# A graph layer on Trainium2: eight gathered blocks to a list in place of nine, four pack buffers in place of three

## The chip, the cores and the metric

One core of one Trainium2 chip runs the whole kernel in one launch. The metric is device time in microseconds (us). The kernel before was run three times, and the median counts.

## The reference, cut to what matters

412,500 edges (`src`, `dst`, weight), sorted by `dst`, join 12,500 nodes of 128 features.

```
combined = concat([x[src] * w, x[dst]], axis=1)
h        = relu(combined @ W1 + b1)
messages = h @ W2 + b2
out      = zeros.at[dst].add(messages)
return layernorm(x + out)
```

The kernel multiplies early: `A = x @ W1[:128]` and `B = x @ W1[128:] + b1` are made once per node, so that an edge needs `relu(w * A[src] + B[dst])`, summed by `dst`, and W2 is applied to the sums.

## The kernel before, in words

**Two ways to reach A[src].** Most edges go by *blocks* of 1024 (8 tiles of 128). For each tile GpSimd issues one indirect DMA that gathers 128 rows of A (`gather`, L838 to L850) into `rows`, a ring of 8 blocks. For a block, SyncE loads weights, positions and a window of 64 rows of B (`load_meta`, `load_at`, `load_window`); ScalarE spreads the positions to one-hots (`spread_one_hots`, L953); TensorE spreads B (`spread_window`, L1661); VectorE forms `w * A + B` in eight instructions (`pre_hidden`, L1201); ScalarE applies relu (`hidden`, L979); TensorE sums the edges (`sum_edges`, L1680); ScalarE copies the sums out (`copy_sums`, L969 and L972); TensorE applies W2 (`messages`, L1688, L1689); VectorE adds to the sums of all nodes (`add_sums`, L1211).

The remaining edges go by *lists* of 3840 (30 tiles), without GpSimd. A list is first sorted by source on VectorE and TensorE in six slices (`find_digits`, `find_places`, `ranks_before`, `place_loads`), one beside each of the first six blocks of a body, and its slots are stored to DRAM (`store_slots`). In the next body the list is consumed: the whole table A, cut in three bf16 parts, is read in 13 *packs* of 768 KB (the last is smaller) and multiplied by one-hots on TensorE. One pack is one step: ScalarE loads it (`load_pack`, L1018 to L1031), spreads and copies (`spread_slots` L997, L1002; `copy_b` L1010; `hidden_slots` L1016); TensorE gathers and scatters (`gather_a` L1742, `gather_b` L1755, `scatter_slots` L1766); VectorE spreads and adds (`spread_kinds` L1386, `hot_slots` L1394, `add_slots` L1404).

**Bodies.** `main_stretch` (L538) writes the order out by hand, one body after another, the same on every engine. Body k has about nine blocks, counts (sorts) list k, consumes list k-1 and, in its first two blocks, finishes list k-2: `sum_list` (L1420) copies what the scatters summed, `finish_list` (L1775, L1776) applies W2, `add_list` (L1433) adds. There are 32 bodies, 30 lists and 291 blocks; body 0 consumes nothing (it splits A in its three parts, 25 groups of four chunks, beside its ten blocks), and body 31 has blocks alone. `steps_in` (L529) deals the steps to the blocks of a body:

```
spread_out = ((-2, -1, 0), (1,), (2, 3), (4,), (5, 6), (7,), (8, 9), (10, 11), (12, 13))
```

**Order on ScalarE within block i** (L1043 to L1075): `copy_sums` of the block before; `hidden`; in the last block of a body, `load_pack` of the first three packs of the next list; the first of the block's steps; the spreading of a finished list's count (L1066); `spread_one_hots` of two blocks ahead; the other steps. A step begins with `load_pack` of the pack three steps ahead. The packs have three buffers; a load waits until TensorE has gathered from the buffer's last pack (`a_gathered`), and goes out on ScalarE's own DMA queue, so that ScalarE's next instruction stands behind it. SyncE loads the rows of slots of the next list in the same last block (`open_list`, L665), after its loads for three blocks ahead, and stores the slots in block 6. `general` (L829) runs only when some edge fits neither way; with these inputs it doesn't run.

Of the kernel before, what the change touches and what calls it, by code (L numbers as in the profile page):

```python
# [22 lines left out]

BODY = 9
LIST_TILES = 30
# [4 lines left out]
PREP_STEPS = 19  # L30
SPARE = 9728

# [51 lines left out]
def gnn_kernel(nc, x, src, dst, edge_weight, W1, b1, W2, b2, out):  # L84
# [11 lines left out]
    while True:  # L96
        LISTS = BODIES - 2
        STD = -(-(E - LISTS * LIST) // BLOCK)
        if STD <= BODIES * BODY + BODY // 2:
            break  # L100
        BODIES += 1
    SIZES = [BODY] * BODIES
    for n in range(abs(STD - BODIES * BODY)):
        SIZES[(n * (BODIES - 1)) % BODIES] += 1 if STD > BODIES * BODY else -1
    STARTS = [sum(SIZES[0:k]) for k in range(BODIES)]
    assert sum(SIZES) == STD and min(SIZES) >= 8
# [26 lines left out]
    with ExitStack() as ctx:  # L133
# [6 lines left out]
        def sem(name):  # L140
            return ctx.enter_context(nc.semaphore(name))
# [99 lines left out]

        a_pack = in_list_room(3 * 12 * D).bitcast(BF16).rearrange("p (r c k d) -> p r c k d", r=3, c=8, k=3)
        slot_row = in_list_room(4 * 512).bitcast(BF16).rearrange("p (r a e) -> p r a e", r=4, a=2)
# [137 lines left out]
        row_loaded = [sem(f"row_loaded{i}") for i in range(4)]  # L381
        pack_loaded = [sem(f"pack_loaded{i}") for i in range(3)]
        b_list_loaded = sem("b_list_loaded")
# [25 lines left out]
        tile_step = sem("tile_step")  # L409
        a_landed = sem("a_landed")  # L410
        b_landed = sem("b_landed")
        dst_turned = sem("dst_turned")
# [101 lines left out]
        def of_list(k, d, per, n):  # L514

            return k * per + (d * per - per + n)
# [12 lines left out]
        def steps_in(k, i):  # L529

            spread_out = ((-2, -1, 0), (1,), (2, 3), (4,), (5, 6), (7,), (8, 9), (10, 11), (12, 13))
            if not 0 < k <= LISTS or i >= len(spread_out):
                return []
            return spread_out[i]
# [258 lines left out]
        def _(pool):  # L795
# [56 lines left out]
            def general():  # L852
# [8 lines left out]
                with pool.Fori(0, EDGE_TILES) as t:  # L861
                    pool.wait_ge(tile_step, TILE_STEPS * t + 4)
                    pool.sem_inc(go, 1)
                    nc.gpsimd.indirect_dma_start(
                        out=a_rows, out_offset=None, in_=A_tab,
                        in_offset=bass.IndirectOffsetOnAxis(ap=index_now[:, 0:1], axis=0)).then_inc(a_landed, DMA)
                    nc.gpsimd.indirect_dma_start(
                        out=b_thirds, out_offset=None, in_=B_tab,
                        in_offset=bass.IndirectOffsetOnAxis(ap=index_now[:, 1:2], axis=0)).then_inc(b_landed, DMA)
                    pool.wait_ge(tile_step, TILE_STEPS * t + INDEX_STEP)  # L870
                    pool.sem_inc(go, 1)
                    nc.gpsimd.indirect_dma_start(
                        out=sum_old, out_offset=None, in_=sum_tab,
                        in_offset=bass.IndirectOffsetOnAxis(ap=index_now[:, 2:3], axis=0),
                    ).then_inc(old_landed, DMA)
                    pool.wait_ge(tile_step, TILE_STEPS * t + TILE_STEPS)
                    pool.sem_inc(go, 1)
                    nc.gpsimd.indirect_dma_start(
                        out=sum_tab, out_offset=bass.IndirectOffsetOnAxis(ap=index_now[:, 2:3], axis=0),
                        in_=sum_new, in_offset=None).then_inc(scattered, DMA)  # L880
# [4 lines left out]
        def _(act):  # L885
# [132 lines left out]
            def load_pack(k, d, r, q):  # L1018

                hold(act, a_gathered, of_list(k, d, PACKS, user_before(r, q, 3) + 1))  # L1020
                slot = at_ring(r, q, 3)
                if q < PACKS - 1:
                    act.dma_start(a_pack[:, slot, :, :, :].rearrange("p c k d -> p c (k d)"),  # L1023
                                 A3_rows[:, 8 * q:8 * q + 8, :]).then_inc(pack_loaded[slot], DMA)
                else:
# [5 lines left out]
                                 ).then_inc(pack_loaded[slot], DMA)  # L1031

            def step_list(k, d, r, j):
                if 3 <= j + 3 < PACKS:
                    load_pack(k, d, r, j + 3)
                if 0 <= j - 1 < PACKS:
                    hidden_slots(k, d, r, j - 1)
                if 0 <= j + 1 < PACKS:
                    copy_b(k, d, r, j + 1)
                if j + 2 < PACKS:  # L1040
                    spread_slots(k, d, r, j + 2)

            def body(k, r, counts, consumes, finishes):  # L1043
                for i in range(SIZES[k]):
# [7 lines left out]
                    if k == 1 and i == 0:  # L1052
                        all_stored(act, A3_stored)
                        for q in range(3):
                            load_pack(1, 0, 0, q)
                    hidden(s, s % ROWS_RING)
                    if 0 < k < LISTS and i == SIZES[k] - 1:
                        for q in range(3):
                            load_pack(k, 1, r, q)
                    for j in todo[:1]:  # L1060
                        step_list(k, 0, 1 - r, j)
                    if finishes and i == 0:
                        act.wait_ge(list_counted, k - 1)
                        hold(act, list_turned, k - 2)
                        act.sem_inc(go, 1)
                        nc.scalar.activation(list_diag[:, :], ident[:, :], ACT.Copy,  # L1066
                                             scale=count_all[:, bass.ds(k + (STD - 2), 1)]).then_inc(list_diag_ready, 1)
                    if not beyond(s + 2, STD):
# [5 lines left out]
                    for j in todo[1:]:  # L1074
                        step_list(k, 0, 1 - r, j)  # L1075

            def stretch():
                act.wait_ge(consts, 19)
                act.wait_ge(list_base_ready, 4)
                main_stretch(act, body)  # L1080
                copy_sums(STD - 1, (STD - 1) % RING)

            def stage_sum(q, slot):
# [37 lines left out]
        def _(dve):  # L1121
# [349 lines left out]
            def stretch():  # L1471
                before_edges()
                main_stretch(dve, body)
                add_sums(STD - 1)
                dve.wait_ge(sum_added, STD)
                dve.wait_ge(list_added, LISTS)

# [10 lines left out]
            def general():  # L1488
# [10 lines left out]
                with dve.Fori(0, EDGE_TILES) as t:  # L1499
# [25 lines left out]
                    assert taken[0] == INDEX_STEP  # L1525
                    dve.wait_ge(a_landed, DMA * t + DMA)
                    dve.wait_ge(b_landed, DMA * t + DMA)
                    then(nc.vector.tensor_tensor(b_rows, b_thirds[:, 0:D], b_thirds[:, D:2 * D], ALU.add))
# [62 lines left out]
        def _(pe):  # L1591
# [141 lines left out]
            def gather_a(k, d, r, q):  # L1733

                pe.wait_ge(a_spread_ready, of_list(k, d, PACKS, q + 1))
                slot = at_ring(r, q, 3)
                pe.wait_ge(pack_loaded[slot], landed_before(k, d, r, q, 3, landings))
                hold(pe, slot_z, of_list(k, d, PACKS, q))
# [80 lines left out]
            def stretch():  # L1819
                main_stretch(pe, body)  # L1820
                messages(STD - 1, (STD - 1) % RING)

            def settle():
# [58 lines left out]
```

## Time and profile before

| | |
|---|---|
| median of 3 runs | 3162.6 us (3162.07 to 3164.37) |
| profiled execution | 3162.14 us |
| its span, first to last instruction | 3160.4 us |
| mean granted TensorE clock | 0.886 |
| busy: TensorE, VectorE, ScalarE, GpSimd | 83%, 78%, 60%, 71% |
| GpSimd gathers | 2328 |
| pack loads of 768 KB on ScalarE's queue | 360 |
| moved by DMA | 692.62 MB, mean 219 GB/s |

The span has a head (tables, columns, the lists' words) up to the first block at 182.7 us, body 0 up to 312.65 us, 31 further bodies up to about 3078 us, and the nodes' layer norm at the end. "Issue" is time in which an engine waited for nothing that the profile shows; an engine that stands in its own DMA instruction appears as PEq, ACTq, SPq and so on.

### The profile page before, as it was taken

How to read it: one execution, taken by the hardware profiler on the slowest of the kernel's cores; microseconds unless marked ns; L12 is line 12 of the kernel's file. 1: busy time of each engine (PE TensorE's matmuls, PEld its weight loads, DVE VectorE, ACT ScalarE, POOL GpSimd, SP SyncE). 2: the span in 40 equal slices, each digit the busy share in tenths (PEclk: the TensorE clock that was granted, in tenths of full speed). 3: DMA queues.
4: the chain of work that ended last, by engine and by line, in shares of the span. 5: the costliest groups of instructions: out<-in, count | busy, mean ns of one | idle time of the engine just before them, and what ended most of it. 6: DMA issues, size and time to landing. Idle time of an engine off the chain costs nothing.

```text
span 3160.4 us, 92952 instructions
## 1 busy us (share of the span) xinstructions
PE 2636.9 (83%) x32179; PEld 2439.5 (77%) x32179; DVE 2457.9 (78%) x7176; ACT 1906.8 (60%) x4077; POOL 2241.8 (71%) x2376
## 2 busy tenths in 40 slices
PE   6645789988999999888988899988888898888763
PEld 5434788888888888888888888888888788888752
DVE  3755788887888888888887888887878788886526
ACT  4434566666666666666666666666666566666527
POOL 2746677777777777777777777777777777777760
PEclk9755899999999999999999999999999999999755
DMA  8756888888888888888888878888878778888525
GB/s 244 251 157 177 234 232 237 232 224 221 238 230 232 230 234 245 243 226 241 226 224 226 226 219 227 242 236 223 224 220 234 213 215 243 231 224 231 136 57 162
DMA packets 892715, 692.62 MB, mean 219 GB/s; under 512 B 201024, under 2 KB 851646, under 8 KB 892151
## 3 DMA queue, kind: packets, MB, share of 16 engines
q10 hardware_dynamic: 392103, 299.89, 31.5%
q1 hardware_dynamic: 425680, 234.33, 28.8%
q0 software_dynamic: 74496, 152.72, 17.8%
q8 instruction: 258, 4.23, 0.6%
q14 instruction: 178, 1.46, 0.2%
HBM read 646.25 MB, written 40.35 MB: 217 GB/s over the span
## 4 chain that ended last, share of the span: by engine, by line
POOL 29%; DVE 27%; issue 16%; PE 15%; DMA 4%; ACT 3%; ACTq 2%; SPq 2%; DVEq 1%; POOLq 0%
POOL rows L847 29%; DVE arrays L1201 6%; DVE arrays L1404 5%; DVE spare L1356 4%; PE bank L1742 3%; PE bank L1680 3%; DVE arrays L1394 3%; PE bank L1766 2%; ACTq L1023 2%; DVE arrays L1190 2%; DVE arrays L1386 2%; PE bank L1755 2%; PE bank L1670 1%; DVE spare L1344 1%; DMA spare<-A_tab 1%
## 5 line engine op out<-in xcount | busy, mean ns | idle before, releaser
L847 POOL DMA_INDIRECT rows<-A_tab,src_now x2328 | 2223.9, 955 | 775.8 <-issue 700.9
L1201 DVE SCALAR_TENSOR_TENSOR arrays<-rows,meta_now,bank 128x128 f32<-128x128 f32 x2328 | 624.0, 338 | 158.9 <-issue 152.3
L1680 PE MATMUL bank<-arrays 128*128 128x64 f32 x4656 | 637.6, 296 | 24.1 <-DVE sumT L1211 12.3
L1680 PEld LDWEIGHTS bank<-arrays 128*128 128x128 f32 x4656 | 609.8, 211 | 33.6 <-issue 25.7
L979 ACT ACTIVATE arrays<-arrays 128x1024 f32<-128x1024 f32 x291 | 307.1, 1055 | 517.8 <-DVE arrays L1201 508.5
L1404 DVE SCALAR_TENSOR_TENSOR arrays<-bank,spare,arrays 128x128 f32<-128x128 f32 x1500 | 420.6, 340 | 239.0 <-PE bank L1742 218.4
L1742 PE MATMUL bank<-spare,arrays 128*128 128x128 bf16 x9000 | 588.5, 224 | 8.8 <-DVE arrays L1404 6.4
L1742 PEld LDWEIGHTS bank<-spare,arrays 128*128 128x128 bf16 x9000 | 554.0, 100 | 15.9 <-issue 11.1
L1766 PE MATMUL bank<-arrays 128*128 128x128 f32 x3000 | 444.3, 294 | 73.3 <-ACT arrays L1016 73.3
L1670 PE MATMUL bank<-b_part,spread 64*128 64x128 bf16 x6984 | 273.6, 230 | 214.5 <-DVE arrays L1201 177.3
L1766 PEld LDWEIGHTS bank<-arrays 128*128 128x128 f32 x3000 | 386.5, 201 | 82.9 <-issue 79.6
L1670 PEld LDWEIGHTS bank<-b_part,spread 64*128 64x128 bf16 x6984 | 225.5, 101 | 266.6 <-issue 228.6
L1010 ACT COPY arrays<-bank 128x512 f32<-128x512 f32 (+1 forms) x390 | 221.3, 568 | 273.1 <-PE bank L1755 245.8
L1755 PE MATMUL bank<-arrays 128*128 128x128 bf16 x4500 | 338.5, 228 | 7.9 <-ACT arrays L1002 7.1
L1016 ACT ACTIVATE arrays<-arrays 128x512 f32<-128x512 f32 (+1 forms) x390 | 233.8, 599 | 146.9 <-issue 125.2
L1755 PEld LDWEIGHTS bank<-arrays 128*128 128x128 bf16 x4500 | 288.2, 104 | 33.2 <-ACT arrays L1002 9.4
L997 ACT ACTIVATE arrays<-arrays,lane 128x512 bf16<-128x512 bf16 (+1 forms) x390 | 275.5, 707 | 9.5 <-DMA arrays<-slot_tab 9.5
L1356 DVE TENSOR_TENSOR spare<-spare,bank 128x1250 bf16<-128x1250 bf16 x180 | 260.3, 1446 | 0.0
L1386 DVE TENSOR_SCALAR arrays<-arrays,lane 128x512 bf16<-128x512 bf16 x780 | 249.2, 360 | 13.1 <-DMA arrays<-slot_tab 13.0
L1394 DVE TENSOR_TENSOR arrays<-bank,spare 128x512 f32<-128x512 f32 (+1 forms) x390 | 256.0, 656 | 0.0
L1002 ACT ACTIVATE arrays<-arrays 128x512 bf16<-128x512 bf16 (+1 forms) x390 | 239.3, 614 | 12.4
L957 ACT ACTIVATE apart<-at_row,spread_no 128x512 bf16<-128x512 bf16 x291 | 205.4, 706 | 32.9 <-DMA b_part<-B_tab 32.9
(156 smaller groups left out, 2842.6 us busy)
## 6 DMA issues: line engine op xcount, KB each, us to landing
spare<-A_tab ACTq DMA_DIRECT2D x360, 768.0 KB
arrays<-slot_tab SPq DMA_DIRECT2D x360, 256.0 KB
rows<-A_tab,src_now POOLq DMA_INDIRECT x2328
at_row<-at_tab SPq DMA_DIRECT2D x582, 64.0 KB
b_part<-B_tab SPq DMA_DIRECT2D x582, 48.0 KB
spare<-A_tab ACTq DMA_DIRECT2D x60, 192.0 KB
B_tab<-arrays SPq DMA_DIRECT2D x24, 384.0 KB, 2.8
A_tab<-spare SPq DMA_DIRECT2D x24, 384.0 KB, 2.8
```

Of the source, the lines that this page charges most:

```text
L847: nc.gpsimd.indirect_dma_start(out=rows[:, slot, t, :], out_offset=None, in_=A_tab, in_offset=bass.IndirectOffsetOnAxis(ap=src_now[:, slot ...
L979: nc.scalar.activation(here, here, ACT.Relu).then_inc(hid_ready, 1)
L1201: last = nc.vector.scalar_tensor_tensor(out=hid[:, slot % 2, t, :], in0=rows[:, slot, t, :], scalar=meta_now[:, slot % RING, 1, t:t + 1], ...
L1356: nc.vector.tensor_tensor(load[:, i % 2, 0:n, :, :], digits[:, i * SLICE:i * SLICE + n, :].unsqueeze(3).broadcast_to((P, n, KINDS, WORDS)) ...
L1386: last = nc.vector.tensor_scalar(a_spread[:, at_ring(r, q, 2), c, 0:n], slot_row[:, slot, 0, 0:n], lane[:, c:c + 1], None, ALU.is_equal)
L1394: nc.vector.tensor_tensor(slot_hot[:, at_ring(r, q, 3), 0:n, :], rank_ps.unsqueeze(1).broadcast_to((P, n, P)), slot_meta[:, r, 1, 4 * q:4 ...
L1404: last = nc.vector.scalar_tensor_tensor(out=here, in0=a_ps[:, j, :], scalar=slot_w[:, r, 4 * q + j:4 * q + j + 1], in1=here, op0=ALU.mult, ...
L1670: last = nc.tensor.matmul(pre_ps[:, h * HALF + i, :], spread[half, slot % 2, i, :], b_part[half, slot, part, :], start=(part == 0), stop=( ...
L1680: last = nc.tensor.matmul(win_ps[:, 0:WINDOW], hid[:, slot % 2, t, :], onehot[:, slot, t, :], start=(t == 0), stop=(t == TILES - 1))
L1742: last = nc.tensor.matmul(a_ps[:, j, :], a_spread[:, at_ring(r, q, 2), c, j * P:(j + 1) * P], a_pack[:, slot, 2 * j + c, part, :], start=( ...
L1755: last = nc.tensor.matmul(b_ps[:, j, :], b_spread[:, at_ring(r, q, 2), j * P:(j + 1) * P], b_list[:, r, part, :], start=(part == 0), stop= ...
L1766: last = nc.tensor.matmul(list_ps, slot_hid[:, at_ring(r, q, 4), j, :], slot_hot[:, at_ring(r, q, 3), j, :], start=(q == 0 and j == 0), st ...
```

## The change

Bodies have eight blocks, or nine in eight of them (0, 1, 5, 10, 15, 20, 25, 30). The arithmetic of L95 to L105 then gives 34 bodies, 33 lists and 280 blocks; the last body consumes a list too, which is finished behind the last block. The packs get a fourth buffer. On ScalarE the loads of the next list's first packs, now four, go to the end of the last block of a body, behind its steps, and within a step `load_pack`, now of the pack four steps ahead, goes to the end. `general` waits on one semaphore in place of two (not shown below).

```diff
-BODY = 9
+BODY = 8
-SPARE = 9728
+SPARE = 11264
...
-        LISTS = BODIES - 2
+        LISTS = BODIES - 1
         STD = -(-(E - LISTS * LIST) // BLOCK)
-        if STD <= BODIES * BODY + BODY // 2:
+        if STD <= BODIES * BODY + BODY:
...
-        SIZES[(n * (BODIES - 1)) % BODIES] += 1 if STD > BODIES * BODY else -1
-    STARTS = [sum(SIZES[0:k]) for k in range(BODIES)]
+        SIZES[(n * 5) % BODIES] += 1 if STD > BODIES * BODY else -1
+    STARTS = [sum(SIZES[0:k]) for k in range(BODIES)] + [STD - 1]
...
-        a_pack = in_list_room(3 * 12 * D).bitcast(BF16).rearrange("p (r c k d) -> p r c k d", r=3, c=8, k=3)
+        a_pack = in_list_room(4 * 12 * D).bitcast(BF16).rearrange("p (r c k d) -> p r c k d", r=4, c=8, k=3)
...
-            spread_out = ((-2, -1, 0), (1,), (2, 3), (4,), (5, 6), (7,), (8, 9), (10, 11), (12, 13))
+            spread_out = ((-2, -1, 0), (1, 2), (3, 4), (5, 6), (7,), (8, 9), (10, 11), (12, 13))
...
 # ScalarE
             def load_pack(k, d, r, q):
-                hold(act, a_gathered, of_list(k, d, PACKS, user_before(r, q, 3) + 1))
-                slot = at_ring(r, q, 3)
+                hold(act, a_gathered, of_list(k, d, PACKS, user_before(r, q, 4) + 1))
+                slot = at_ring(r, q, 4)
...
             def step_list(k, d, r, j):
-                if 3 <= j + 3 < PACKS:
-                    load_pack(k, d, r, j + 3)
                 if 0 <= j - 1 < PACKS:
                     hidden_slots(k, d, r, j - 1)
                 if 0 <= j + 1 < PACKS:
                     copy_b(k, d, r, j + 1)
                 if j + 2 < PACKS:
                     spread_slots(k, d, r, j + 2)
+                if 4 <= j + 4 < PACKS:
+                    load_pack(k, d, r, j + 4)
...
                     hidden(s, s % ROWS_RING)
-                    if 0 < k < LISTS and i == SIZES[k] - 1:
-                        for q in range(3):
-                            load_pack(k, 1, r, q)
                     for j in todo[:1]:
                         step_list(k, 0, 1 - r, j)
...
                     for j in todo[1:]:
                         step_list(k, 0, 1 - r, j)
+                    if 0 < k < LISTS and i == SIZES[k] - 1:
+                        for q in range(4):
+                            load_pack(k, 1, r, q)
...
                 copy_sums(STD - 1, (STD - 1) % RING)
+                spread_count(BODIES)
...
 # VectorE
                 add_sums(STD - 1)
+                sum_list(BODIES, BODIES % 2)
                 dve.wait_ge(sum_added, STD)
+                add_list(BODIES)
...
 # TensorE
                 messages(STD - 1, (STD - 1) % RING)
+                pe.wait_ge(sum_added, STD)
+                finish_list(BODIES)
```

`spread_count` is the code of L1063 to L1067, moved into a function; body 1 also loads four packs in place of three at its start.

## Rows read from the trace of the kernel before

**Rows 1.** The page, part 1: busy time of each engine.
```profile
PE 2636.9 (83%) x32179; PEld 2439.5 (77%) x32179; DVE 2457.9 (78%) x7176; ACT 1906.8 (60%) x4077; POOL 2241.8 (71%) x2376
```
**Rows 2.** Line 847 by itself, and its busy time in one stretch.
```profile
L847 POOL DMA_INDIRECT rows<-A_tab,src_now x2328: 940/944/1775, 72.2 to 3066.7; - x194
...
400.00:800.00 400.00, 302.76 (x320) 0.94 0.84 232
```
**Rows 3.** Waits: us in total, times, the longest.
```profile
DVE arrays L1201 <- issue: 152.3, 28, 8.9
ACT arrays L1016 <- issue: 125.2, 34, 6.2
```
**Rows 4.** Line 1420, once a body, from 400 to 2000 us and from 2000 to 3000 us.
```profile
L1420 DVE COPY spare<-bank x19: 290/292/293, 413.2 to 1985.5; 128x128 f32<-128x128 f32 x19
...
L1420 DVE COPY spare<-bank x11: 280/283/292, 2074.8 to 2981.4; 128x128 f32<-128x128 f32 x11
```
**Rows 5.** VectorE's timeline, line 1201 alone, the blocks of body 10 and the next.
```profile
1101.19 2.15 DVE L1201 SCALAR_TENSOR_TENSOR arrays<-rows,meta_now,bank 128x128 f32<-128x128 f32 x8
...
1118.10 2.14 DVE L1201 SCALAR_TENSOR_TENSOR arrays<-rows,meta_now,bank 128x128 f32<-128x128 f32 x8
...
1126.85 2.15 DVE L1201 SCALAR_TENSOR_TENSOR arrays<-rows,meta_now,bank 128x128 f32<-128x128 f32 x8
...
1137.15 2.14 DVE L1201 SCALAR_TENSOR_TENSOR arrays<-rows,meta_now,bank 128x128 f32<-128x128 f32 x8
...
1145.29 2.15 DVE L1201 SCALAR_TENSOR_TENSOR arrays<-rows,meta_now,bank 128x128 f32<-128x128 f32 x8
...
1155.71 2.14 DVE L1201 SCALAR_TENSOR_TENSOR arrays<-rows,meta_now,bank 128x128 f32<-128x128 f32 x8
...
1163.64 2.14 DVE L1201 SCALAR_TENSOR_TENSOR arrays<-rows,meta_now,bank 128x128 f32<-128x128 f32 x8
...
1172.97 2.14 DVE L1201 SCALAR_TENSOR_TENSOR arrays<-rows,meta_now,bank 128x128 f32<-128x128 f32 x8
...
1182.12 2.15 DVE L1201 SCALAR_TENSOR_TENSOR arrays<-rows,meta_now,bank 128x128 f32<-128x128 f32 x8
...
1186.55 2.14 DVE L1201 SCALAR_TENSOR_TENSOR arrays<-rows,meta_now,bank 128x128 f32<-128x128 f32 x8
```
**Rows 6.** The chain that ended last, from 1090 to 1125 us: one piece.
```profile
1100.02 4.78 ACTq L1023
```
**Rows 7.** ScalarE's timeline at the end of body 9.
```profile
1098.94 1.06 ACT L979 ACTIVATE arrays<-arrays 128x1024 f32<-128x1024 f32 x1 [1.57 <-issue]
1098.95 5.85 ACTq L1023 DMA_DIRECT2D spare<-A_tab  x3
1104.85 0.63 ACT L1016 ACTIVATE arrays<-arrays 128x512 f32<-128x512 f32 x1 [4.84 <-issue]
...
1107.16 0.19 ACT L969 COPY win_sum<-bank 128x64 f32<-128x64 f32 x1
```
**Rows 8.** Stretches around the end of bodies 9 and 17: PE, PEld, DVE, ACT, POOL, PEclk, DMA.
```profile
1096.77:1118.10 21.33, 17.34 (x211) 16.06 (x209) 14.59 (x45) 11.83 (x26) 16.15 (x18) 0.92 0.93 252
1795.00:1821.20 26.20, 21.76 (x210) 20.04 (x208) 14.22 (x45) 11.91 (x28) 19.79 (x22) 0.74 0.83 230
```
**Rows 9.** The page, parts 3 and 6: ScalarE's queue (packets, MB, share) and its loads.
```profile
q10 hardware_dynamic: 392103, 299.89, 31.5%
q1 hardware_dynamic: 425680, 234.33, 28.8%
q0 software_dynamic: 74496, 152.72, 17.8%
...
spare<-A_tab ACTq DMA_DIRECT2D x360, 768.0 KB
```
**Rows 10.** VectorE's timeline, line 1201: the first block of body 1, the last block.
```profile
312.65 2.14 DVE L1201 SCALAR_TENSOR_TENSOR arrays<-rows,meta_now,bank 128x128 f32<-128x128 f32 x8
...
3069.20 2.16 DVE L1201 SCALAR_TENSOR_TENSOR arrays<-rows,meta_now,bank 128x128 f32<-128x128 f32 x8 [7.71 <-issue]
```

More of the change, by code:

```diff
@@ L381, in gnn_kernel @@
         row_loaded = [sem(f"row_loaded{i}") for i in range(4)]
-        pack_loaded = [sem(f"pack_loaded{i}") for i in range(3)]
+        pack_loaded = [sem(f"pack_loaded{i}") for i in range(4)]
         b_list_loaded = sem("b_list_loaded")
@@ L409, in gnn_kernel @@
         tile_step = sem("tile_step")
-        a_landed = sem("a_landed")
-        b_landed = sem("b_landed")
+        pair_landed = sem("pair_landed")
         dst_turned = sem("dst_turned")
@@ L865, in general @@
                         out=a_rows, out_offset=None, in_=A_tab,
-                        in_offset=bass.IndirectOffsetOnAxis(ap=index_now[:, 0:1], axis=0)).then_inc(a_landed, DMA)
+                        in_offset=bass.IndirectOffsetOnAxis(ap=index_now[:, 0:1], axis=0)).then_inc(pair_landed, DMA)
                     nc.gpsimd.indirect_dma_start(
                         out=b_thirds, out_offset=None, in_=B_tab,
-                        in_offset=bass.IndirectOffsetOnAxis(ap=index_now[:, 1:2], axis=0)).then_inc(b_landed, DMA)
+                        in_offset=bass.IndirectOffsetOnAxis(ap=index_now[:, 1:2], axis=0)).then_inc(pair_landed, DMA)
                     pool.wait_ge(tile_step, TILE_STEPS * t + INDEX_STEP)
@@ L1031, in load_pack, with spread_count @@
                                  ).then_inc(pack_loaded[slot], DMA)
+            def spread_count(k):
+                act.wait_ge(list_counted, k - 1)
+                hold(act, list_turned, k - 2)
+                act.sem_inc(go, 1)
+                nc.scalar.activation(list_diag[:, :], ident[:, :], ACT.Copy,
+                                     scale=count_all[:, bass.ds(k + (STD - 2), 1)]).then_inc(list_diag_ready, 1)
             def step_list(k, d, r, j):
-                if 3 <= j + 3 < PACKS:
-                    load_pack(k, d, r, j + 3)
                 if 0 <= j - 1 < PACKS:
@@ L1053, in body @@
                         all_stored(act, A3_stored)
-                        for q in range(3):
+                        for q in range(4):
                             load_pack(1, 0, 0, q)
                     hidden(s, s % ROWS_RING)
-                    if 0 < k < LISTS and i == SIZES[k] - 1:
-                        for q in range(3):
-                            load_pack(k, 1, r, q)
                     for j in todo[:1]:
@@ L1062, in body @@
                     if finishes and i == 0:
[L1063 to L1067, printed above, removed]
+                        spread_count(k)
                     if not beyond(s + 2, STD):
@@ L1075, in body @@
                         step_list(k, 0, 1 - r, j)
+                    if 0 < k < LISTS and i == SIZES[k] - 1:
+                        for q in range(4):
+                            load_pack(k, 1, r, q)
             def stretch():
@@ L1525, in general @@
                     assert taken[0] == INDEX_STEP
-                    dve.wait_ge(a_landed, DMA * t + DMA)
-                    dve.wait_ge(b_landed, DMA * t + DMA)
+                    dve.wait_ge(pair_landed, 2 * DMA * t + 2 * DMA)
                     then(nc.vector.tensor_tensor(b_rows, b_thirds[:, 0:D], b_thirds[:, D:2 * D], ALU.add))
@@ L1735, in gather_a @@
                 pe.wait_ge(a_spread_ready, of_list(k, d, PACKS, q + 1))
-                slot = at_ring(r, q, 3)
-                pe.wait_ge(pack_loaded[slot], landed_before(k, d, r, q, 3, landings))
+                slot = at_ring(r, q, 4)
+                pe.wait_ge(pack_loaded[slot], landed_before(k, d, r, q, 4, landings))
                 hold(pe, slot_z, of_list(k, d, PACKS, q))
```

## The prediction, made before the changed kernel was run

> **What bounds the kernel now.** I read the page's busy times first, then GpSimd's gather line, then the waits, then the period of a body, then one body block by block, then the end of a body on ScalarE.
>
> No engine is busy for more than 83% of the span [rows 1], so the question is who waits. GpSimd looks idle for 29%, but is not: 320 gathers in 400 us are one in 1.25 us though one takes 0.94, and from the first to the last the pace is (3066.7 - 72.2) / 2327 = 1.287, body 0's waits included [rows 2]. It is one clock of the kernel: a block costs it 8 x 1.25 = 10.0 us, nine cost 90.
>
> The rest of the kernel has its own period. In the first two thirds 19 bodies begin 18 periods of (1985.5 - 413.2) / 18 = 87.35 us, below 90; in the last third ten periods are (2981.4 - 2074.8) / 10 = 90.66 [rows 4]. So the blocks that GpSimd gathers ahead (up to eight) are eaten at 3 us a body until about 2000 us; only from there do the consumers wait for it, and of VectorE's waits on blocks, 152.3 us, the last block's is one, 7.71 [rows 3, 10]. The kernel stands close to a balance between GpSimd and its consumers, with GpSimd the bound at the end. Fewer blocks help only as far as the consumers' body shrinks too; that is the whole question.
>
> A body of the consumers, from the starts of pre_hidden [rows 5]: the blocks' slots after the first are 8.75 (step 1), 10.30 (2, 3), 8.14 (4), 10.42 (5, 6), 7.93 (7), 9.33 (8, 9), 9.15 (10, 11), sum 64.02. The last block, with steps 12 and 13, takes 4.43, and the first 16.91. I call last and first together the boundary: 21.34 here, and on average 87.35 - 64.02 = 23.33.
>
> Why the first block is so long: ScalarE finishes hidden and issues three pack loads; the first two go in about a microsecond, the third holds ScalarE for 4.78 us and is on the chain [rows 6, 7]. Behind it stand relu of step 12 (1104.85), then, 2.3 us later, the copy of the last block's sums (1107.16), and for that TensorE and VectorE wait. Over the run the idle time ahead of that relu is 125.2 us, 4.2 for each of 30 lists, 6.2 at most [rows 3]. I read it as a queue that takes two packs and lets the third in as the first drains.
>
> **The change part by part.** *Blocks and lists.* 11 blocks less are 88 gathers less, 110 us of GpSimd. 34 bodies average 8.24 blocks, so GpSimd's body is 82.4 us (65.9 gathers at 1.25). Three more lists are paid by the consumers.
>
> *The dealing of the steps.* Two steps cost 2.3 us more than one where slices are sorted (10.30 and 10.42 against 8.14 and 7.93). New slots after the first: (1, 2) 8.75 + 2.3 = 11.05; (3, 4) 10.30; (5, 6) 10.42; (7) 7.93; (8, 9), now beside the sixth slice, 10.42; (10, 11), beside the turning of the slots, 9.33. Sum 59.45: 4.6 less than before. A ninth block without a step, in 7 of the 32 bodies 1 to 32, costs between 4.43 and 10.0; I take 5 as nearest to a block with little list work, 1.1 a body.
>
> *The moved loads.* They pass the steps 12 and 13 and one spread_one_hots on ScalarE (their work is what now stands between 1104.85 and 1107.16), no other queue; what they now hold up is copy_sums of the last block, the first thing of the next body. Order alone gains nothing: copy_sums waited for the loads and then for those 2.3 us of work; now for the work and then for the loads. What may be saved is TensorE's scatters, done before messages in place of right in front of it: 0.5. TensorE has nothing to do without copy_sums (messages stands first in its body), VectorE neither (add_sums follows sum_list). A load's wait for a_gathered is met: pack 12 is gathered in step 11.
>
> *The fourth load.* No row has one. Below, 0.4 to 0.6, the issue of an unhindered load (three take 5.85 of which 4.78 are one). Above: 299.89 MB take 31.5% of the engines' span, so a pack of 768 KB that had all engines takes 2.6 us, and one that shares them evenly with the two other queues (28.8% and 17.8%) 7.8 [rows 9]. I take 5.0, near the 4.2 that the third waits, and above it since the third enters before its turn is fully drained while the fourth needs a whole further pack gone.
>
> *The clock.* At the end of body 9 the granted clock averages 0.92 over the boundary, at the end of body 17 0.74, and that boundary is 4.9 us longer [rows 8]; more of it at the lower of the two levels, 1.2 GHz. The average of 23.33 lies 0.4 of the way between the two, so that 2.9 more is the most; with a longer wait I expect more of the long kind and add 1.25, under half.
>
> Boundary after: 23.33 + 5.0 - 0.5 + 1.25 = 29.1. Body: 59.45 + 29.1 + 1.1 = 89.65. GpSimd's 82.4 is below it: it runs into its full ring and waits.
>
> *Loads within the steps.* A load four steps ahead and behind its step leaves as before to one step earlier; 0.4 each, the same number per list. Cover is ScalarE's idle time, 40% [rows 1]. Without it a step pays 0.4.
>
> *SyncE.* The rows of slots are loaded one block after the slots are stored, not two; SyncE then waits for that store, and the loads for three blocks ahead stand before it, those of the next body behind it. Two blocks in hand (20 us) hide a few us.
>
> *Buffer and room.* A fourth buffer removes a wait that no row shows; general doesn't run: nothing. *Head:* three more lists in the words of the lists; at most a tenth of 182.7 us grows by a tenth: 2. Body 0 has one block less but the same 25 groups: 0, at best 13 (a tenth of its 130 us) back.
>
> *End.* The last body's two-step slots sort nothing: 9.15 each, as (10, 11) does; one step 7.93 - 1.3 = 6.6; with the first block 29.1 - 4.4 = 24.7 the way to its last block is 5 x 9.15 + 6.6 + 24.7 = 77. Behind that block come its steps and one finished list; 5, about the 4.43 of such a block, 0 to 10.
>
> **Sum**, against the profiled execution (3162.14; span 3160.4, 1.7 beside it; the median is 0.5 higher): 312.65 + 2 to body 1 [rows 10]; 32 x 89.65 = 2869; 77; from the last block's start to the end 3160.4 - 3069.2 = 91, + 5; + 1.7: **3358 us**, 6% slower. With the fourth load at 2.6 and no clock loss it is 3240, at 7.8 and the full clock loss about 3500.
>
> **The rivals.** *A, faster:* the loads' wait vanishes in the new place. For it: steps 12 and 13 no longer stand behind the loads, and packs have a buffer more. Against it: copy_sums does stand behind them, and it was the last to be waited for. The place is ScalarE between step 13 and copy_sums; the price is the wait of loads three and four; it decides where both together cost under about 3 us a list, as the boundary is then at most 22 and the body at most GpSimd's 82.4. GpSimd would be the bound to the end: last gather 3066.7 - 88 x 1.25 = 2956.7, + 93.7 to the end, + 5 + 2 + 1.7: 3059.
>
> The Trainium skill has a rule that speaks for A (DMA: Bandwidth & Descriptors, "Issuing engines are not separate DMA queues"): the issuing engine's time to start a DMA is usually small beside the DMA itself. By it the fourth load would cost ScalarE only its issue and the time would be A's; the 4.78 us of the third load say that here it is not small [rows 6].
>
> *B, nearly no change:* the fourth load's wait is hidden (the packs drain faster, since the consumers hold GpSimd back), the third's stays. Boundary 23.33, body 83.9: 32 x 5.77 = 185 less than the forecast, 3173, between 3130 and 3240.
>
> *C, slower still:* the packs can't be brought in time. Six steps in a row now follow at 5.3 us a step (31.8 us for three slots), and a pack that shares the engines evenly takes up to 7.8; the engines are at 0.93 of their time in the boundary [rows 8]. The four buffers take up most; if not, some 2 to 4 us a body more, 3420 to 3490.
>
> That the change doesn't do what it says I leave out: 34, 33 and 280 follow from its arithmetic.
>
> **How the numbers follow.** Main forecast 0.65 (3240 to 3440), A 0.16, B 0.14, C 0.05. B lies 0.03 within 0.2%, 0.02 faster, 0.09 slower; 0.2% (6 us) is about what a measurement of this kernel can tell from no change. So faster 0.18, same 0.03, slower 0.79. The range 3120 to 3440 holds the main case, nearly all of B and a little of A; the main case's own is 3240 to 3440.
>
> **What would show it.** Right: four loads at the end of a body, the third and the fourth each holding ScalarE for 4 to 6 us; copy_sums behind them; an idle TensorE for some 9 us there; line 1420 with a period near 89 us; GpSimd waiting for pre_hidden in every body. Wrong: a fourth load of 0.5 us, or a period of 82 to 83 with GpSimd's pace unbroken (A), or 84 (B). A period above 91 with TensorE waiting for packs is C.

## The result, and the profile after

The changed kernel takes 3266.6 us (median of four runs, 3264.4 to 3275.8) against 3162.3 us of the kernel before: ratio 1.033, 95% interval 1.031 to 1.036. The profiled execution takes 3268.09 us with a span of 3266.3, and the readings below are made against it. In the code after, the lines of interest have moved: `pre_hidden` 1205, `sum_list` 1424, `load_pack` 1022, `copy_sums` 968, `spread_slots` 996, `spread_kinds` 1390, `gather` 846, `one_hots` 1194 (VectorE's first instruction on a block, done two blocks ahead; it waits for that block's loads, the window of B among them), and on SyncE `store_slots` 661 and the rows of slots 653.

Of the page, the busy times, which answer to [rows 1]:

```profile
PE 2717.9 (83%) x33561; PEld 2522.1 (77%) x33561; DVE 2571.2 (79%) x7444; ACT 1966.0 (60%) x4209; POOL 2165.0 (66%) x2288
```

GpSimd fell from 71% to 66%, as 88 gathers are gone and the span is longer. Line 846 by itself, with its waits, and line 1424, which answers to [rows 4], between 400 and 3150 us:

```profile
L846 POOL DMA_INDIRECT rows<-A_tab,src_now x2240: 938/944/1955, 70.2 to 3116.8; - x187
...
  DMA src_now<-col_src: 218.3, 100
...
L1424 DVE COPY spare<-bank x32: 280/283/290, 404.5 to 3107.3; 128x128 f32<-128x128 f32 x32
```

A body now takes (3107.3 - 404.5) / 31 = 87.19 us for 8.2 blocks, where before it took 87.35 for nine in the first two thirds. GpSimd waits 218.3 us for its next indices, as SyncE may load them only when a place in the ring is free: it is six or seven blocks ahead to the end, and the consumers alone set the time.

The waits (us in total, times, the longest) that are new or have grown, beside [rows 3]:

```profile
ACT win_sum L968 <- issue: 195.1, 35, 11.5
DVE arrays L1390 <- DMA arrays<-slot_tab: 136.9, 34, 10.8
DVE arrays L1194 <- DMA b_part<-B_tab: 124.3, 38, 11.1
```

The first is the one that was predicted: `copy_sums` behind pack loads in which ScalarE stands. The second, VectorE waiting for the rows of slots, was costed at nothing; before it was 13.0 us in two places. The third, `one_hots` waiting for a window of B that SyncE loaded late, was costed at nothing too; before it was 18.5 us in four places.

VectorE's timeline, line 1205 alone: the blocks of body 13, the first of body 14 and the one behind it. It answers to [rows 5].

```profile
1365.25 2.15 DVE L1205 SCALAR_TENSOR_TENSOR arrays<-rows,meta_now,bank 128x128 f32<-128x128 f32 x8
1383.86 2.15 DVE L1205 SCALAR_TENSOR_TENSOR arrays<-rows,meta_now,bank 128x128 f32<-128x128 f32 x8
1394.93 2.14 DVE L1205 SCALAR_TENSOR_TENSOR arrays<-rows,meta_now,bank 128x128 f32<-128x128 f32 x8
...
1442.67 2.14 DVE L1205 SCALAR_TENSOR_TENSOR arrays<-rows,meta_now,bank 128x128 f32<-128x128 f32 x8
1449.58 2.15 DVE L1205 SCALAR_TENSOR_TENSOR arrays<-rows,meta_now,bank 128x128 f32<-128x128 f32 x8
1468.97 2.14 DVE L1205 SCALAR_TENSOR_TENSOR arrays<-rows,meta_now,bank 128x128 f32<-128x128 f32 x8
```

The slots from the second block to the last are 1442.67 - 1383.86 = 58.81 (predicted 59.45; the first of them, steps 1 and 2, is 11.07 against 11.05). The boundary, the last block and the next first one, is 1468.97 - 1442.67 = 26.30. Over the 32 boundaries its mean is 26.84: 23.33 before, 29.1 predicted. The 3.5 us more, 32 times, are 112 us; without them the time would be about that of the kernel before, as the whole loss is 104.

There are two kinds. **Behind a body of eight blocks** (25 of 32, mean 26.3) the chain that ended last runs through the rows of slots:

```profile
1442.18 0.33 SPq L661
...
1448.73 8.73 DMA arrays<-slot_tab
1457.48 0.54 DVE arrays L1390 x2
1458.30 0.23 DVE sumT L1215
1458.66 3.65 PE bank L1685 x16
1462.31 1.28 PE bank L1760 x12
1463.59 2.27 PE bank L1747 x24
```

SyncE's timeline shows why they are late:

```profile
1430.87 0.37 SPq L645 DMA_DIRECT2D arrays<-list_tab  x1
1442.18 0.67 SPq L661 DMA_DIRECT2D slot_tab<-spare  x2
1442.98 0.40 SPq L620 DMA_DIRECT2D meta_now<-col_meta  x1
...
1448.26 0.35 SPq L668 DMA_DIRECT2D arrays<-B_tab  x1
1448.73 2.33 SPq L653 DMA_DIRECT2D arrays<-slot_tab  x4
```

From 1431.2 to 1442.18 SyncE stands in the block before the last for the slots that it is to store. The loads for the coming blocks, a window of B among them, stand behind that wait, and the rows behind those: issued at 1448.73, 6.1 us into the last block, landed at 1457.48. VectorE waits for the window first and for the rows next:

```profile
1448.98 0.69 DVE L1194 TENSOR_TENSOR arrays<-bank,meta_now 128x512 f32<-128x512 f32 x1 [2.40 <-DMA b_part<-B_tab]
...
1457.48 0.84 DVE L1390 TENSOR_SCALAR arrays<-arrays,lane 128x512 bf16<-128x512 bf16 x2 [5.48 <-DMA arrays<-slot_tab]
```

Over the 25 boundaries the two waits average 3.3 and 4.3 us. Between them VectorE has only `pre_hidden` and `sum_list` to do, and behind its `spread_kinds` stands `add_sums`, for which TensorE waits. ScalarE's timeline at the same boundary, which answers to [rows 7]:

```profile
1447.26 1.01 ACTq L1022 DMA_DIRECT2D spare<-A_tab  x2
...
1448.31 5.07 ACTq L1022 DMA_DIRECT2D spare<-A_tab  x2
1453.47 0.21 ACT L968 COPY win_sum<-bank 128x64 f32<-128x64 f32 x1 [5.27 <-issue]
...
1457.48 0.72 ACT L996 ACTIVATE arrays<-arrays,lane 128x512 bf16<-128x512 bf16 x1 [2.60 <-DMA arrays<-slot_tab]
```

Two loads go in one microsecond, the third and the fourth hold ScalarE for 5.07; it is through 4 us before the rows are there.

**Behind a body of nine blocks** (7 of 32, mean 28.7) the store has a block more, and it is the other way round. ScalarE at the start of body 6, behind the nine of body 5:

```profile
753.04 1.03 ACTq L1022 DMA_DIRECT2D spare<-A_tab  x2
...
754.10 11.01 ACTq L1022 DMA_DIRECT2D spare<-A_tab  x2
765.21 0.21 ACT L968 COPY win_sum<-bank 128x64 f32<-128x64 f32 x1 [11.50 <-issue]
```

SyncE's line there, 3.5 us into the last block and ahead of the packs:

```profile
752.45 1.92 SPq L653 DMA_DIRECT2D arrays<-slot_tab  x4
```

The rows are there earlier (VectorE's wait for them, 2.42 us, ends at 757.79, ahead of `copy_sums`), but the two loads hold ScalarE for 11.01 us instead of 5.07, and `copy_sums` ends the wait. Over a whole run the two loads hold it for 4.6 us where the rows go behind them and 8.9 where the rows go first.

So three theories went into the experiments. **L**: the loads that hold ScalarE make the loss. **R**: the late rows make it. **J**: both, as whichever is issued first delays the other, and to take one away only uncovers the other.

### The profile page after: what moved, and what is told of

Its sections match the earlier page's. It is cut to its first block, busy times and chain, and to the rows that moved or that the text cites. A ratio compares the mean times of both kernels' runs of the same rounds, so it can differ in the third digit from the quotient of the medians.

```text
span 3266.3 us, 96279 instructions
## 1 busy us (share of the span) xinstructions
PE 2717.9 (83%) x33561; PEld 2522.1 (77%) x33561; DVE 2571.2 (79%) x7444; ACT 1966.0 (60%) x4209; POOL 2165.0 (66%) x2288
## 4 chain that ended last, share of the span: by engine, by line
DVE 51%; PE 16%; issue 10%; DMA 9%; SPq 6%; ACT 3%; ACTq 3%; DVEq 2%; POOL 0%; POOLq 0%
DVE arrays L1408 11%; DVE arrays L1205 10%; DVE spare L1360 7%; DVE arrays L1398 6%; DMA arrays<-slot_tab 6%; DVE arrays L1390 5%; PE bank L1685 4%; PE bank L1747 4%; DVE arrays L1194 4%; ACTq L1022 3%; PE bank L1760 2%; DVE spare L1348 2%; DVE arrays L1357 2%; DVE arrays L1365 2%; PE bank L1675 1%
## 5 line engine op out<-in xcount | busy, mean ns | idle before, releaser
L846 POOL DMA_INDIRECT rows<-A_tab,src_now x2240 | 2146.9, 958 | 904.9 <-issue 655.9
L1747 PE MATMUL bank<-spare,arrays 128*128 128x128 bf16 x9900 | 654.8, 225 | 30.5 <-DVE arrays L1408 30.4
L1747 PEld LDWEIGHTS bank<-spare,arrays 128*128 128x128 bf16 x9900 | 613.7, 101 | 43.4 <-issue 40.1
L1408 DVE SCALAR_TENSOR_TENSOR arrays<-bank,spare,arrays 128x128 f32<-128x128 f32 x1650 | 462.0, 340 | 202.9 <-PE bank L1747 202.9
L1390 DVE TENSOR_SCALAR arrays<-arrays,lane 128x512 bf16<-128x512 bf16 (+1 forms) x858 | 270.3, 357 | 136.9 <-DMA arrays<-slot_tab 136.9
L1760 PE MATMUL bank<-arrays 128*128 128x128 bf16 x4950 | 372.0, 228 | 2.0 <-ACT arrays L1001 2.0
L1760 PEld LDWEIGHTS bank<-arrays 128*128 128x128 bf16 x4950 | 321.1, 105 | 24.7 <-ACT arrays L1001 3.2
L996 ACT ACTIVATE arrays<-arrays,lane 128x512 bf16<-128x512 bf16 (+1 forms) x429 | 303.2, 707 | 59.6 <-DMA arrays<-slot_tab 59.5
L1194 DVE TENSOR_TENSOR arrays<-bank,meta_now 128x512 f32<-128x512 f32 x280 | 190.0, 678 | 126.8 <-DMA b_part<-B_tab 124.3
L1693 PE MATMUL bank<-win_sum,w_sb 128*128 128x64 f32 x560 | 111.3, 282 | 197.9 <-ACT fold_count L971 196.7
```

Source lines behind the costliest of these rows:

```text
L846: nc.gpsimd.indirect_dma_start(out=rows[:, slot, t, :], out_offset=None, in_=A_tab, in_offset=bass.IndirectOffsetOnAxis(ap=src_now[:, slot ...
L1194: nc.vector.tensor_tensor(onehot[:, slot, :, :], window_ps.unsqueeze(1).broadcast_to((P, TILES, WINDOW)), meta_now[:, slot, 0, :].unsqueez ...
L1390: last = nc.vector.tensor_scalar(a_spread[:, at_ring(r, q, 2), c, 0:n], slot_row[:, slot, 0, 0:n], lane[:, c:c + 1], None, ALU.is_equal)
L1408: last = nc.vector.scalar_tensor_tensor(out=here, in0=a_ps[:, j, :], scalar=slot_w[:, r, 4 * q + j:4 * q + j + 1], in1=here, op0=ALU.mult, ...
L1747: last = nc.tensor.matmul(a_ps[:, j, :], a_spread[:, at_ring(r, q, 2), c, j * P:(j + 1) * P], a_pack[:, slot, 2 * j + c, part, :], start=( ...
L1760: last = nc.tensor.matmul(b_ps[:, j, :], b_spread[:, at_ring(r, q, 2), j * P:(j + 1) * P], b_list[:, r, part, :], start=(part == 0), stop= ...
```

## Experiments

The means in the text are worked out from the starts of `pre_hidden`, the loads, `copy_sums` and `spread_kinds` at all boundaries of a trace, in us from the start of the last block. Every time is a median of four runs with the ratio to the kernel before on the same chip.

**1. A burst of three** (the fourth load goes to the end of step -1, after `copy_sums`; at the start of body 1 likewise, not shown).

```diff
-                if 4 <= j + 4 < PACKS:
+                if 3 <= j + 4 < PACKS:
                     load_pack(k, d, r, j + 4)
...
-                        for q in range(4):
+                        for q in range(3):
                             load_pack(k, 1, r, q)
```

> The changed kernel with three packs loaded at the end of a body; the fourth goes to the end of step -1. Theories: L, the third and fourth load hold ScalarE and so the copy of the last block's sums; R, the rows of slots come late, since SyncE stands in block 6 until the slots are copied, and VectorE's first spread_kinds waits for them; J, both, as packs and rows share the DMA engines and whichever is issued first delays the other. L: the 25 boundaries behind eight-block bodies lose the fourth load's hold of 2.7 us, the 7 behind nine-block bodies 4.7: 100 us less, about 3167. R: only the latter gain, about 3233. J: between, 3170 to 3235, with the rows landing a little earlier.

3229.9 us, 1.023 (1.020 to 1.025). Behind eight blocks the hold falls to 1.8 and the boundary stays: 26.2 instead of 26.3. Only the seven behind nine blocks fall, from 28.7 to 23.6. The time is R's (3233); J's range holds it too, and L is off by 63 us.

**2. A burst of two** (the third and the fourth pack at the ends of steps -2 and -1).

```diff
-                if 4 <= j + 4 < PACKS:
+                if 2 <= j + 4 < PACKS:
                     load_pack(k, d, r, j + 4)
...
-                        for q in range(4):
+                        for q in range(2):
                             load_pack(k, 1, r, q)
```

> The changed kernel with two packs loaded at the end of a body; the third and fourth go to the end of steps -2 and -1. L: both holds gone, 4.3 us in 25 boundaries and 10 in 7: about 3089. R: only the 7 gain: about 3240. J: the rows land some 3 us earlier with two packs less ahead of them, the 7 gain 6: about 3150.

3198.4 us, 1.012 (1.010 to 1.014), between R and J. The waits of this kernel:

```profile
DVE arrays L1390 <- DMA arrays<-slot_tab: 138.7, 34, 9.5
...
ACT win_sum L968 <- issue: 7.1, 8, 2.2
```

ScalarE's hold is gone (195.1 to 7.1 us), VectorE's wait for the rows is as it was (136.9 to 138.7), and the boundary behind eight blocks is still 25.7. L is refuted for 25 of 32 bodies: with all of its wait gone they gain 0.6 us each.

**3. The rows early** (SyncE stores the slots in block 7, behind that block's loads, instead of in block 6 ahead of them). It undoes the lateness, of the rows and of the windows that stood behind the same wait, and leaves the burst of four.

```diff
                     if i == 6 and counts:
                         load_list(k + 1)
+                    if i == 7 and counts:
                         store_slots(k)
```

> The changed kernel with one move on SyncE: the slots are stored in block 7 behind that block's loads, not in block 6, so that SyncE doesn't stand in block 6; the rows of slots should be issued some 4 us earlier in the eight-block bodies. L: no change, about 3266. R: 25 boundaries shorter by 4 us, about 3165. J: the rows are then ahead of the packs as behind nine-block bodies now, the loads hold ScalarE for 10 us in place of 4.3 and the boundary grows from 26.3 to 29.5: slower, about 3340.

3294.9 us, 1.042 (1.041 to 1.044): slower than the change, where R had it 101 us faster; J had the direction and 45 us too much. The waits:

```profile
ACT win_sum L969 <- issue: 267.1, 32, 10.3
...
DVE arrays L1391 <- DMA arrays<-slot_tab: 28.4, 7, 10.5
```

and ScalarE at a boundary behind eight blocks:

```profile
1451.14 1.04 ACTq L1023 DMA_DIRECT2D spare<-A_tab  x2
1452.22 8.21 ACTq L1023 DMA_DIRECT2D spare<-A_tab  x2
1460.53 0.21 ACT L969 COPY win_sum<-bank 128x64 f32<-128x64 f32 x1 [8.44 <-issue]
```

The rows now go out at 1.8 us, and behind eight blocks VectorE waits neither for them nor for a window, but the same two loads hold ScalarE for 7.8 us on average instead of 4.6, and every boundary is like those behind nine blocks: 28.4. R alone is refuted too. The loads themselves are as in the change, so it is the earlier issue of SyncE's loads, ahead of the packs, that lengthens the hold.

**4. Both** (the edits of 2 and 3 together).

> e2 and e3 together. L: as e3 alone, about 3089. R: as e2 alone, about 3165. J: neither packs nor rows are waited for any more; the body falls to GpSimd's 82.4 us and the time to 3060 to 3090, faster than both kernels.

3067.7 us, 0.971 (0.969 to 0.973): 199 us below the change, where the one edit gives 68 and the other loses 28. A boundary behind eight blocks takes 19.1 us. VectorE at such a one, between the last of the list's sums and the rows:

```profile
1354.79 0.29 DVE L1425 COPY spare<-bank 128x128 f32<-128x128 f32 x1 [1.20 <-PE bank L1772]
1355.00 0.16 DVE L1429 TENSOR_REDUCE count_all<-arrays 128x1 f32<-128x13 f32 x1
1355.07 0.74 DVE L1391 TENSOR_SCALAR arrays<-arrays,lane 128x512 bf16<-128x512 bf16 x2
```

Line 1391 follows with no wait. GpSimd's line in this kernel:

```profile
L847 POOL DMA_INDIRECT rows<-A_tab,src_now x2240: 938/944/1962, 69.0 to 2966.5; - x187
...
  DMA src_now<-col_src: 68.3, 16
```

It waits 68.3 us for indices instead of 218.3, and it is the bound towards the end. The smaller burst has a price as well: TensorE waits 62.8 us for packs, in 25 places, and in the change nowhere. J's range (3060 to 3090) holds. The four kernels side by side, with the mean hold of the third and fourth load of the burst and the start of `spread_kinds` behind eight blocks:

| | loads' hold | `spread_kinds` at | boundary | time |
|---|---|---|---|---|
| four loads, late rows (the change) | 4.6 | 14.5 | 26.3 | 3266.6 |
| two loads, late rows | none | 14.1 | 25.7 | 3198.4 |
| four loads, early rows | 7.8 | 8.3 | 28.4 | 3294.9 |
| two loads, early rows | none | 8.7 | 19.1 | 3067.7 |

**5. The dealing alone**: the change with three buffers, and three loads in the places of before.

```diff
-        a_pack = in_list_room(4 * 12 * D).bitcast(BF16).rearrange("p (r c k d) -> p r c k d", r=4, c=8, k=3)
+        a_pack = in_list_room(3 * 12 * D).bitcast(BF16).rearrange("p (r c k d) -> p r c k d", r=3, c=8, k=3)
...
             def step_list(k, d, r, j):
+                if 3 <= j + 3 < PACKS:
+                    load_pack(k, d, r, j + 3)
...
                     hidden(s, s % ROWS_RING)
+                    if 0 < k < LISTS and i == SIZES[k] - 1:
+                        for q in range(3):
+                            load_pack(k, 1, r, q)
```

> The changed kernel's eight-block bodies, lists and dealing, with the three pack buffers and the place of the three loads as in the kernel before. L: the boundary stays at the 23 us of before, about 3165 (the prediction's rival B). J: the rows of slots are issued 6 us into the last block in place of 2 and land behind three packs, so the boundary is about 25.5 in the 25 eight-block bodies, as with three loads in the new place: about 3230.

3226.8 us, 1.021 (1.019 to 1.023), at J. The eight blocks with their dealing lose 65 us without any fourth load: `spread_kinds` starts at 14.4 us and the boundary behind eight blocks is 26.2. VectorE's wait has another name here:

```profile
DVE arrays L1194 <- DMA b_part<-B_tab: 223.4, 39, 11.1
...
DVE arrays L1390 <- DMA arrays<-slot_tab: 56.2, 21, 10.2
```

Behind eight blocks it is 7.2 us for a window and 0.4 for the rows, where the change has 3.3 and 4.3; the sum, 7.6, is the same. So what is late is what stands behind SyncE's wait, windows and rows. No run makes the rows early and leaves the windows late, and how the loss divides between the two is not shown.

**6. The loads alone**: the kernel before with its nine blocks and its dealing, but four buffers, and four loads behind the steps of the last block. The edit is that of the diff ahead of the prediction in `a_pack`, `load_pack`, `step_list` and the burst, with `SPARE` and `general`'s semaphore as they come with it.

> The kernel before (nine blocks, its dealing, 30 lists, the last body without a list) with the four pack buffers and the changed kernel's place of the loads, four at the end of a body. The rows of slots are early here (issued 2 us into the last block). L and J: the loads hold ScalarE some 10 us, as behind nine-block bodies of the changed kernel, the boundary grows from 23.3 to about 29.5 and the body to 93.5: 30 bodies give about 3300. R: no difference, about 3162 to 3170.

3226.9 us, 1.022 (1.019 to 1.025). This is the price of the loads where the rows are early in every body: its boundary is 28.3, 5.0 above the 23.33 of before, with a hold of 7.8 for the last two loads. Its waits:

```profile
ACT win_sum L968 <- issue: 242.3, 32, 9.9
```

The time is 73 us below what was expected. About half of that is the last body, which has blocks alone: before, it ran at GpSimd's 10 us a block, but here GpSimd had filled its ring, and the blocks start mostly 4 to 5 us apart until the ring is empty (49.4 us to the last block, 89.9 before). The rest is the size of the other bodies, 92.3 us where 93.5 were expected.

**7. The place alone**: the change with its four loads ahead of steps 12 and 13, where before had three.

```diff
                     hidden(s, s % ROWS_RING)
+                    if 0 < k < LISTS and i == SIZES[k] - 1:
+                        for q in range(4):
+                            load_pack(k, 1, r, q)
...
                         step_list(k, 0, 1 - r, j)
-                    if 0 < k < LISTS and i == SIZES[k] - 1:
-                        for q in range(4):
-                            load_pack(k, 1, r, q)
```

> The changed kernel with the four loads in the old place, ahead of steps 12 and 13. The prediction held that the move by itself gains nothing. L: the copy of the last sums is as late as now, 3266 within 15. J: the packs are issued 2.4 us earlier still against the rows, which land where they landed; the same 3266 within 15. If the move had been worth its 2.3 us of work a body it would be 3340.

3229.7 us, 1.023 (1.020 to 1.025), 37 us below the change. L and J had it within 15 us of the change, and the prediction held the move to be worth nothing; all missed. The loads go out 2.4 us earlier, at 2.2 us, ahead of the rows of slots also behind nine blocks: there the hold falls from 8.9 to 5.0 and the boundary from 28.7 to 24.2, and 7 x 4.5 = 32 us of the gain are there. Behind eight blocks the boundary falls by 0.4 alone, with the rows on the chain as they were; VectorE's wait is 7.3 us for a window and 0.4 for the rows:

```profile
1421.11 8.76 DMA arrays<-slot_tab
1429.90 0.54 DVE arrays L1390 x2
```

**8. The store in the last block of every body** (4, with `i == SIZES[k] - 1` in place of `i == 7`).

> The version with two loads and the later store, with the store in the last block of a body also where it has nine. There the rows were still issued 5.6 us into the last block and seven boundaries took 25 us. J: those seven go to 19; GpSimd is already the bound in the last third, so at most 20 us are gained, 3050 to 3068; L: no change, 3068.

3067.9 us, 0.970 (0.968 to 0.973): no gain over 4. The seven boundaries behind nine blocks were expected at 19 and stay at 24.2 in the mean, as they did with the store a block earlier. The store was not what made the rows late there. They are issued 5.1 us into the last block on average (4.3 in experiment 4, 1.8 behind eight blocks), since the block before the last is short: in body 10 of experiment 4 it takes 3.6 us against 8.8 behind eight blocks, and SyncE's loads for coming blocks, which stand before the rows, run until 4.2 us into the last block. With GpSimd as the bound near the end, two of the seven in experiment 4 and one here wait 9 to 11 us for a block besides.

**9 and 10. Fewer blocks behind body 0.** Body 0 splits A and has no list to consume, and GpSimd waits there. So 9 gives it twelve blocks and four later bodies nine, and 10 gives it all eight extra ones; otherwise they are 4.

```diff
-        SIZES[(n * 5) % BODIES] += 1 if STD > BODIES * BODY else -1
+        SIZES[0 if n < 4 else n * 4 - 8] += 1 if STD > BODIES * BODY else -1
```

```diff
-        SIZES[(n * 5) % BODIES] += 1 if STD > BODIES * BODY else -1
+        SIZES[0] += 1 if STD > BODIES * BODY else -1
```

> The kernel of e4 (two packs, early rows of slots) with the eight extra blocks dealt otherwise: body 0 has twelve gathered blocks instead of nine, the bodies 8, 12, 16 and 20 one more than eight each. In body 0 GpSimd waits for indices (68 us of waits in e4) and the consumers take some 2.5 us for a block more, where elsewhere a ninth block costs them 7 to 8 us. If the consumers and GpSimd now share the bound as e4's ring of gathered blocks says (seven ahead at the start, one ahead from body 21), three blocks less later save 3 x 7.2 = 22 us of consumers and 3 x 10 = 30 us of GpSimd, less some 7 us in body 0: 3040 to 3048 us. If GpSimd fetches in body 0 at its full pace already, nothing is saved there and the time stays at 3062 to 3068 us.

> The kernel of e4 with all eight extra blocks in body 0 (sixteen gathered blocks there, eight in every other body). If body 0 takes them in GpSimd's waits, seven blocks less later save up to 70 us of GpSimd's pace, and body 0 grows by 17 to 50 us: 3015 to 3050 us. If body 0 becomes bound by GpSimd (some 16 x 10 = 160 us and the wait for the first indices, instead of 130), the gain is eaten and the time is 3050 to 3065 us. In e9 and e10 every boundary behind an eight-block body should stay at 18 to 21 us.

3045.3 us, 0.963 (0.962 to 0.965), and 3025.7 us, 0.957 (0.956 to 0.959), both inside the gain expected. Line 847 and line 1425 (from 300 to 2930 us) of the second:

```profile
L847 POOL DMA_INDIRECT rows<-A_tab,src_now x2240: 938/944/1956, 71.2 to 2927.0; - x187
...
  DMA src_now<-col_src: 30.5, 18
...
L1425 DVE COPY spare<-bank x32: 291/292/293, 423.9 to 2868.6; 128x128 f32<-128x128 f32 x32
```

A body takes (2868.6 - 423.9) / 31 = 78.86 us and GpSimd waits for 30.5 us in all, 23.1 of them in one piece: its engine and the consumers end close together. It is the fastest kernel of the study, 137 us below the kernel before and 241 below the change.

## Why the prediction was right, and where it was not

The forecast was 3358 us and the profiled execution 3268: slower, within the range and within the main case's own, by 3.4% where the forecast's number was 6.2%. SyncE's part and the moved loads were wrong in kind, and that the number came within range in spite of it is partly luck. By its steps:

- **What bounds.** Right. The consumers' body became the bound and GpSimd ran into its full ring. As it waits for indices that SyncE may not load yet, its wait is named by the index load (218.3 us), and by `pre_hidden` in few places.
- **The dealing.** Right: 58.8 against 59.45 in the body shown, 11.07 against 11.05 in the slot that it made.
- **The boundary.** Mis-sized, 26.84 against 29.1, which with the rest of the body makes 32 x (89.65 - 87.37) = 73 of the 90 us missed; 87.37 is from the first block of body 1 to that of the last body. And the agreement that is left is in part for another reason. The mechanism of the forecast, the third and the fourth load ahead of `copy_sums`, was there where the rows were early: 28.7 behind nine blocks, 28.3 and 28.4 in experiments 6 and 3, near the 29.1. Behind nine blocks the third takes 4.1 us and the fourth 4.8 (5.0 in the sum). Behind eight blocks they take 1.7 and 2.9, and in these 25 boundaries the fourth load cost next to nothing, as experiment 1 shows (26.3 with it in the burst, 26.2 with it in a step): the late loads of SyncE ended the wait.
- **SyncE**, costed at nothing, is the step that failed. The text saw the one block in place of two and put "two blocks in hand (20 us)" against it. The rows have no such cover, as the first thing that VectorE does with the next list, in its very first block, needs them. The windows have one block and not two: what SyncE loads in one block `one_hots` reads in the next, and VectorE waits 124.3 us for them. With three loads in their old place the eight blocks and this lateness lose 65 us (experiment 5); with a burst of two, the lateness alone is worth 131 (3198.4 in experiment 2 against 3067.7 in experiment 4).
- **The moved loads**, "order alone gains nothing": wrong. The move loses 37 us (experiment 7), 32 of them behind nine blocks, where it puts the loads behind the early rows. The text counted the instructions passed on ScalarE and said that no other queue is passed; in time SyncE's is.
- **The ends.** Body 1 starts at 309.3 (314.65 in the sum), the last body takes 69.8 (77), and the tail 91.2 (96): 17 us in all, each too high.
- **The clock.** Right in direction. Two boundaries of the changed kernel by stretches, which answer to [rows 8] (PEclk is the third column from the end):

```profile
1442.67:1468.97 26.30, 19.75 (x205) 18.38 (x204) 14.55 (x44) 12.35 (x28) 16.73 (x18) 0.81 0.92 257
...
749.04:779.00 29.96, 16.32 (x168) 14.75 (x167) 12.94 (x40) 10.34 (x21) 22.65 (x25) 0.66 0.87 235
```

Where TensorE waits longer, more of the boundary is at the lower level, 1.2 GHz: 0.81 and 0.66, against 0.92 over a boundary of 20.5 us in experiment 4. Over all boundaries the granted clock averages 0.80 before, 0.77 after and 0.93 in experiment 4. What of a boundary's length this makes was not measured by itself.

Rival A, the faster side, decided where loads three and four cost under 3 us together, with GpSimd as the bound, and was priced at 3059. The change is not that, but experiment 4, which takes away that wait and the one for SyncE's late loads, is profiled at 3063.7. B's hidden fourth load would have left the boundary at 23.33, and C's wait of TensorE for packs is not among the waits after (it appears in experiment 4). The Trainium skill's rule beside it (DMA: Bandwidth & Descriptors, "Issuing engines are not separate DMA queues") has two halves. That the queues of all issuing engines share the same DMA engines and interleave agrees with experiment 3, where loads issued earlier on SyncE's queue lengthen the hold of those on ScalarE's (7.8 us against 4.6). That the time to issue is usually small beside the DMA itself does not hold for this burst: two loads take 1.0 us and the next two 5.07 to 11.01.

That both go through the same 16 engines is argued and not shown by itself: four rows of 256 KB are a third more than a pack, and by the prediction's 2.6 us for a pack that has all engines they would take 3.5; the hold grows by 3.2 from the change to experiment 3. What is open is how much of the seven boundaries behind nine blocks in experiments 4 and 8 would go with earlier rows.

## What to carry to other kernels

When a body gets shorter, list what each queue must have done by the body's end and count its blocks of slack again, for the queue that is not in the diff too: a transfer needed by the first instruction of the next stage has no cover at all. Where two waits end close together, taking one away shows little, or makes it worse; make the two-by-two before dropping either. And a burst of loads is best cut to what goes out without holding the engine (two loads here), the rest put behind work that others wait for.

## What the runs showed of the hardware

The time that an engine stands in issuing loads is not a property of the load: the same 768 KB load takes 0.4 us within the steps, in the changed kernel 0.4 as first of a burst, 0.6 to 1.8 as second, 1.4 to 6.0 as third and 2.4 to 5.7 as fourth, and the last two take more when loads of another queue were issued just ahead of them (4.6 us for both without, 7.8 with). A wait of 11 us on SyncE for a store, with small loads behind it, is seen far from there, as VectorE's waits for rows and windows: 136.9 and 124.3 us in the changed kernel, 28.4 and 14.0 with the store moved alone (experiment 3).
